# First half of a mixture's tokens routed and scattered inside the attention ahead of it

### What does this kernel compute?

```python
# layer 0, attention: 16 heads of 8, 77 keys
Q, K, V = heads(Q_decoder @ Wq + bq), heads(K_encoder @ Wk + bk), heads(V_encoder @ Wv + bv)
attn = softmax(einsum('bhqd,bhkd->bhqk', Q, K) / sqrt(D_K), axis=-1)
out = einsum('bhqk,bhkd->bhqd', attn, V) @ Wo + bo
# layer 0, mixture
probs = softmax(xf @ router_w.T, axis=-1)
topv, topi = top_k(probs, 2)
topv = topv / (topv.sum(axis=-1, keepdims=True) + 1e-09)
cw = (one_hot(topi, e) * topv[..., None]).sum(axis=1)
h = gelu(einsum('td,edh->teh', xf, w1), approximate=False)
y = einsum('teh,ehd->ted', h, w2)
out = einsum('te,ted->td', cw, y)
# around them
x = x + tanh(g_xattn[0]) * attention(layernorm(x), ctx_1024, ctx_1024)
x = x + tanh(g_ffn[0]) * mixture(layernorm(x))
```

### What was edited?

In layer 0 the routing of the first 16 batches moves into the attention's turns 13 to 33, in pieces: variance (12 batches in turn 14, four in turn 18), normalising (turns 15 and 19), router transposes (turns 16 to 19), logits (18 to 21), exponent (21), picking (22), placing (23), weights and tile experts (24), and scatters from turn 24 on, three a turn and five in the last. The last turns from 12 on are unrolled. The mixture then routes the second half alone. In layer 3 the same pieces, which lay in turns 17 to 21, are spread over turns 13 to 22, and the scatters of a turn come ahead of GpSimd's products in place of behind them. The weights of the experts leave `pick_experts` and become a function of their own.

```diff
-def head_attention(nc, m, sem, layer, w, clear):
+def head_attention(nc, m, sem, layer, w, r, clear):
...
+    EARLY = HBATCH - GB
+    ROUTE, LATE = EARLY + 2, HBATCH + 2
+    TRANSPOSE_STEPS = (ROUTE + 2, ROUTE + 3, ROUTE + 4, LATE + 1)
+    LOGITS_STEPS = tuple(t + 2 for t in TRANSPOSE_STEPS)
+    EXP = LOGITS_STEPS[-1]
+    PICK, PLACE = EXP + 1, EXP + 2
+    SCATTER = PLACE + 1
+    PER_STEP = 3
...
 # GpSimd, ahead of the products of the turn
+                    if routes and isinstance(b, int) and b >= SCATTER:
+                        if b == SCATTER:
+                            pool.wait_ge(m.scratch_cleared, 16 * (HALVES * SLOTS // (128 * SLOT_ROWS)))
+                            pool.wait_ge(s["route_ranked"], 1)
+                        for pair in range((b - SCATTER) * PER_STEP, 2 * HBATCH if b == B + 1 else (b - SCATTER + 1) * PER_STEP):
+                            nc.gpsimd.indirect_dma_start(m.sorted_x[0][:, :], bass.IndirectOffsetOnAxis(r.slot[:, 0, pair % 2, pair // 2:pair // 2 + 1], 0),
+                                                         r.xn[:, pair // 2, :], None).then_inc(m.scattered[layer][0], 16)
...
 # ScalarE, first in the turn
+                    if at is not None and at - 1 in TRANSPOSE_STEPS:
+                        g = TRANSPOSE_STEPS.index(at - 1)
+                        act.wait_ge(s["route_xt_in_psum"], g + 1)
+                        wait(act, s["route_logits"], g - 1)
+                        nc.scalar.copy(r.xts[:, g % 2 * GT:(g % 2 + 1) * GT], m.psum[:, 4, :]).then_inc(s["route_xts"], 1)
...
 # ScalarE, last in the turn
+                    if at in (ROUTE, LATE):
+                        lo, hi = (0, EARLY) if at == ROUTE else (EARLY, HBATCH)
+                        act.wait_ge(s["route_var"], 1 if at == ROUTE else 2)
+                        nc.scalar.activation(m.sd2[:, lo:hi], m.var2[:, lo:hi], ACT.Sqrt, bias=m.eps[:, 0:1]).then_inc(s["route_sd"], 1)
+                        preload(nc, m, ACT.Exp)
+                    if at == EXP:
+                        act.wait_ge(s["route_exp_wanted"], 1)
+                        nc.scalar.activation(r.probs[:, 0, :, :], r.probs[:, 0, :, :], ACT.Exp).then_inc(s["route_exp"], 1)
...
 # VectorE, between the masked keys and the softmax sum of the turn
+                    if at in (ROUTE, LATE):
+                        lo, hi = (0, EARLY) if at == ROUTE else (EARLY, HBATCH)
+                        dve.wait_ge(s["route_moments"], 1 if at == ROUTE else 2)
+                        variance_of_x(nc, m, dve, s["route_parts"], s["route_var"], lo, hi, 0 if at == ROUTE else 1, True)
+                    if at in (ROUTE + 1, LATE + 1):
+                        lo, hi = (0, EARLY) if at == ROUTE + 1 else (EARLY, HBATCH)
+                        rstd_of_x(nc, m, dve, s["route_sd"], s["route_rstd"], s["route_shift"], lo, hi, 0 if lo == 0 else 1, True)
+                        for n in range(lo, hi):
+                            ins = nc.vector.tensor_scalar(r.xn[:, n, :], m.x[:, n, :], m.rstd2[:, n:n + 1], m.shift2[:, n:n + 1], ALU.mult, ALU.add)
+                        ins.then_inc(s["route_xn"], 1)
+                    if at == PICK:
+                        dve.wait_ge(s["route_exp"], 1)
+                        pick_experts(nc, m, r, 0, link, s["route_picked"])
+                    if at == PLACE:
+                        dve.wait_ge(s["route_counts_read"], 2)
+                        place_in_slots(nc, m, r, 0, link, s["route_ranked"])
+                    if at == PLACE + 1:
+                        weigh_experts(nc, m, r, 0, link)
+                        expert_of_tiles(nc, m, r, 0, link, s["route_known"])
...
 # TensorE: logits and counts ahead of the output projection, router transposes last in the turn
+                        if at in LOGITS_STEPS:
+                            g = LOGITS_STEPS.index(at)
+                            pe.wait_ge(s["route_xts"], g + 1)
+                            for t in range(GB):
+                                mm = nc.tensor.matmul(m.psum[:, 7, 256 + (g * GB + t) * E0:256 + (g * GB + t + 1) * E0],
+                                                      r.xts[:, g % 2 * GT + t * S:g % 2 * GT + (t + 1) * S], m.router_t[:, :], start=True, stop=True)
+                            mm.then_inc(s["route_logits"], 1)
...
+                    if at in TRANSPOSE_STEPS:
+                        g = TRANSPOSE_STEPS.index(at)
+                        pe.wait_ge(s["route_xn"], 1 if g < PGROUPS - 1 else 2)
+                        wait(pe, pt_read[2], b)
+                        for t in range(GB):
+                            mm = nc.tensor.transpose(m.psum[:, 4, t * S:(t + 1) * S], r.xn[:, g * GB + t, :], m.ident[:, :])
+                        mm.then_inc(s["route_xt_in_psum"], 1)
...
 # sparse_experts
-    PLACED = 1 if layer == 3 else 0
+    PLACED = 1
...
 # latent attention
-        ROUTE = HBATCH + 1
-        SCATTER = ROUTE + 5
+        EARLY = HBATCH - GB
+        ROUTE, LATE = EARLY + 1, HBATCH + 1
+        TRANSPOSE_STEPS = (ROUTE + 2, ROUTE + 3, ROUTE + 4, LATE + 2)
+        RANK = LATE + 3
+        SCATTER = RANK + 2
```

More of the change, by code:

```diff
@@ L70, in pipeline, with pipeline4 @@
     step(n, 0, False, False, True)
-def pipeline4(eng, step, n=B):
+def pipeline4(eng, step, n=B, looped=None):
+    looped = n - 2 if looped is None else looped
     for i in range(-1, 4):
         step(i, i % 2, True, i >= 0, i >= 1, i >= 2)
-    with eng.Fori(0, (n - 6) // 2) as i:
+    with eng.Fori(0, (looped - 4) // 2) as i:
         step(i * 2 + 4, 0, True, True, True, True)
         step(i * 2 + 5, 1, True, True, True, True)
-    for i in range(n - 2, n + 2):
+    for i in range(looped, n + 2):
         step(i, i % 2, i < n - 1, i < n, i <= n, True)
@@ L111, in allocate @@
     m.shift = sb("x_shift", [S, B])
+    m.mean2_2, m.halves2, m.var2, m.sd2, m.rstd2, m.shift2 = (sb(f"x_second_{n}", [S, HBATCH]) for n in ("mean", "halves", "var", "sd", "rstd", "shift"))
     m.eps = sb("layernorm_eps", [128, 1])
@@ L305, in preload, with variance_of_x @@
     nc.scalar.activation(m.unused[:, column:column + 1], m.one[:, 0:1], func)
-def variance_of_x(nc, m, dve, parts_ready, var_ready, n=B):
-    even_mean, even_m2, odd_mean, odd_m2 = (m.moments[:, 0:n, c] for c in (1, 2, 4, 5))
-    mean2, halves, var = m.mean2[:, 0:n], m.halves[:, 0:n], m.var[:, 0:n]
+def variance_of_x(nc, m, dve, parts_ready, var_ready, lo=0, hi=B, before=0, second=False):
+    even_mean, even_m2, odd_mean, odd_m2 = (m.moments[:, lo:hi, c] for c in (1, 2, 4, 5))
+    if second:
+        mean2, halves, var = m.mean2_2[:, lo:hi], m.halves2[:, lo:hi], m.var2[:, lo:hi]
+    else:
+        mean2, halves, var = m.mean2[:, lo:hi], m.halves[:, lo:hi], m.var[:, lo:hi]
     nc.vector.tensor_tensor(mean2, even_mean, odd_mean, ALU.add).then_inc(parts_ready, 1)
@@ L315, in variance_of_x, with rstd_of_x @@
     nc.vector.tensor_tensor(var, even_m2, odd_m2, ALU.add).then_inc(parts_ready, 1)
-    dve.wait_ge(parts_ready, 3)
+    dve.wait_ge(parts_ready, before * 4 + 3)
     nc.vector.scalar_tensor_tensor(halves, halves, 0.25, halves, ALU.mult, ALU.mult).then_inc(parts_ready, 1)
-    dve.wait_ge(parts_ready, 4)
+    dve.wait_ge(parts_ready, before * 4 + 4)
     nc.vector.scalar_tensor_tensor(var, var, 1.0 / D, halves, ALU.mult, ALU.add).then_inc(var_ready, 1)
[L322 to L328, removed]
-def head_attention(nc, m, sem, layer, w, clear):
+def rstd_of_x(nc, m, dve, sd_ready, rstd_ready, shift_ready, lo=0, hi=B, before=0, second=False):
+    dve.wait_ge(sd_ready, before + 1)
+    if second:
+        rstd, shift, mean2, sd = m.rstd2[:, lo:hi], m.shift2[:, lo:hi], m.mean2_2[:, lo:hi], m.sd2[:, lo:hi]
+    else:
+        rstd, shift, mean2, sd = m.rstd[:, lo:hi], m.shift[:, lo:hi], m.mean2[:, lo:hi], m.sd[:, lo:hi]
+    nc.vector.reciprocal(rstd, sd).then_inc(rstd_ready, 1)
+    dve.wait_ge(rstd_ready, before + 1)
+    nc.vector.scalar_tensor_tensor(shift, mean2, -0.5, rstd, ALU.mult, ALU.mult).then_inc(shift_ready, 1)
+    dve.wait_ge(shift_ready, before + 1)
+def head_attention(nc, m, sem, layer, w, r, clear):
     over_heads = layer == 2
@@ L418, in step @@
                     nxt = 1 - par
+                    at = b if routes and isinstance(b, int) else None
+                    if at is not None and at - 1 in TRANSPOSE_STEPS:
[3 more added lines that the diff above has]
+                        nc.scalar.copy(r.xts[:, g % 2 * GT:(g % 2 + 1) * GT], m.psum[:, 4, :]).then_inc(s["route_xts"], 1)
                     if tail:
@@ L464, in _, with link @@
                 rstd_of_x(nc, m, dve, s["sd_ready"], s["rstd_ready"], s["shift_ready"])
+                count_links = [0]
+                def link(ins):
+                    count_links[0] += 1
+                    ins.then_inc(s["route_link"], 1)
+                    dve.wait_ge(s["route_link"], count_links[0])
                 def step(b, par, front, middle, back, tail):
                     nxt = 1 - par
```

(53 more changed lines are left out.)

99 lines of the change are left out of this document (57 added, 42 removed).

### What did one profiled run look like?

One profiled execution on the slowest core, in us unless ns is written; L12 is line 12 of the kernel. 1 busy time (PEld: TensorE's weight loads), 2 busy tenths in 40 slices (PEclk: granted clock), 3 DMA queues, 4 the chain that ended last, 5 costly groups with the idle time before them and its releaser, 6 DMA issues. The chain is left out here.

```text
span 1967.1 us, 32647 instructions
## 1 busy us (share of the span) xinstructions
PE 1545.4 (79%) x10543; PEld 1206.3 (61%) x10543; DVE 1079.9 (55%) x2413; ACT 674.8 (34%) x1661; POOL 782.4 (40%) x1037
## 2 busy tenths in 40 slices
PE   2999971499934786888887887899988888539996
PEld 2777751398923654666664445677777676438774
DVE  3676762022435977677676886555555544314454
ACT  1555530032313332444443333344453333201111
POOL 1454417501443344334433332444433565250334
PEclk9999975699975598999998998999998999669998
DMA  8000002366710000000000000000000000227652
GB/s 283 1 0 0 0 1 69 128 211 204 242 48 11 1 1 0 1 0 0 0 0 0 0 0 1 1 0 0 0 1 1 9 14 16 82 80 215 198 149 79
DMA packets 90854, 100.65 MB, mean 51 GB/s; under 512 B 11156, under 2 KB 73804, under 8 KB 90125
## 3 DMA queue, kind: packets, MB, share of 16 engines
q1 hardware_dynamic: 53490, 69.07, 11.1%
q0 software_dynamic: 8192, 16.79, 2.8%
q10 hardware_dynamic: 29083, 13.66, 2.4%
HBM read 70.92 MB, written 28.57 MB: 51 GB/s over the span
## 5 line engine op out<-in xcount | busy, mean ns | idle before, releaser
L399 POOL TENSOR_TENSOR exp_scores<-exp_scores,softmax_recip 128x308 f32<-128x308 f32 x256 | 181.6, 741 | 250.3 <-DVE softmax_recip L510 250.3
L1003 PE MATMUL psum<-sorted_transposed_ffn,tile_weights_ffn 128*128 128x256 f32 x736 | 193.3, 409 | 63.7 <-issue 34.5
L805 POOL DMA_INDIRECT gathered_rows_ffn<-sorted_y,slot_ffn x128 | 121.0, 946 | 300.3 <-DMA sorted_y<-expert_rows_ffn 212.2
L1003 PEld LDWEIGHTS psum<-sorted_transposed_ffn,tile_weights_ffn 128*128 128x128 f32 x736 | 141.3, 202 | 90.9 <-issue 37.3
L528 PE MATMUL psum<-identity,exp_scores 128*77 128x128 f32 x1024 | 155.0, 285 | 30.1 <-POOL exp_scores L399 27.1
L1652 POOL TENSOR_TENSOR exp_scores_xattn<-exp_scores_xattn,softmax_recip_xattn 128x1640 f32<-128x1640 f32 x32 | 93.5, 2923 | 202.5 <-DVE softmax_recip_xattn L1812 202.5
L528 PEld LDWEIGHTS psum<-identity,exp_scores 128*77 128x77 f32 x1024 | 115.3, 149 | 59.0 <-POOL exp_scores L399 44.9
L414 ACT COPY probs_transposed<-psum 77x512 f32<-77x512 f32 x192 | 112.2, 584 | 109.2 <-PE psum L528 106.8
L1012 PE MATMUL psum<-tile_weights_ffn,hidden_ffn 128*128 128x128 f32 x1104 | 142.6, 280 | 2.4 <-issue 2.4
L1012 PEld LDWEIGHTS psum<-tile_weights_ffn,hidden_ffn 128*128 128x128 f32 x1104 | 135.2, 197 | 3.0 <-issue 2.8
L599 PE MATMUL psum<-probs_transposed,v_padded 77*32 77x128 f32 x2048 | 128.9, 275 | 6.8 <-ACT probs_transposed L414 6.7
(11 more groups left out here) (333 smaller groups left out, 3360.6 us busy)
## 6 DMA issues: line engine op xcount, KB each, us to landing
tile_weights_ffn<-in_L_ffn_packed_dram SPq DMA_DIRECT2D x46, 512.0 KB
tile_weights_ffn<-in_L_ffn_packed_dram SPq DMA_DIRECT2D x46, 384.0 KB
sorted_rows_ffn<-sorted_x SPq DMA_DIRECT2D x92, 128.0 KB
sorted_y<-expert_rows_ffn ACTq DMA_DIRECT2D x92, 128.0 KB
sorted_x<-zeros SPq DMA_DIRECT2D x4, 1472.0 KB, 13.1
x_residual<-in_x_dram SPq DMA_DIRECT2D x4, 512.0 KB, 11.8
sorted_x<-xn_ffn,slot_ffn POOLq DMA_INDIRECT x128
gathered_rows_ffn<-sorted_y,slot_ffn POOLq DMA_INDIRECT x128
```

Of the source, the lines that this page charges most:

```text
L399: nc.gpsimd.tensor_tensor(e[:, par, heads, :], e[:, par, heads, :], rec.to_broadcast([S, HG, KC]), ALU.mult).then_inc(s["probs_ready"], 1)
L805: nc.gpsimd.indirect_dma_start(yg[:, n % 4, k, :], None, m.sorted_y[half][:, :], bass.IndirectOffsetOnAxis(slot[:, half, k, b:b + 1], 0)). ...
L1003: mm = nc.tensor.matmul(m.psum[:, 2 * (n % 2) + half, c * TILE:(c + 1) * TILE], w[:, n % DEPTH, at:at + 128], xst[:, n % 2, :], start=True ...
```

### How fast was the old version?

| What | Value |
|---|---|
| time, median of 3 runs (lowest, highest) | 1970.13 us (1967.01, 1972.39) |
| profiled execution: its time, its span | 1968.87 us, 1967.1 us |
| busy share of the span: TensorE, VectorE, GpSimd, ScalarE | 79%, 55%, 40%, 34% |
| mean granted TensorE clock (share of full) | 0.892 |
| GpSimd scatters of line 794 (second column of the page's groups) | 96, 961 ns each, 96.7 us idle before them |
| 16-head attention of layer 0: last VectorE instruction ends | 267.18 us |
| first scatter of mixture 0 starts | 298.00 us |

### What was predicted before the run?

Bounds: the 16-head attention's ring of VectorE, GpSimd and TensorE, then TensorE waiting for routing and scatters. 51 us gained, 33 lost, 3 gained by finer pieces: net 21 us, so 1949 us, range 1922 to 1977 us.

### Did it help?

Run time went down by 2.3%.

The changed kernel takes 1921.71 us (median of 8 runs, 1918.14 to 1922.87); the kernel before takes 1965.73 us on the same chips. The ratio is 0.9771 with a 95% interval of 0.9754 to 0.9787, so 45 us or 2.3% faster. The forecast was 1949 us, with 1922 us as the lower end of its range.

What follows compares the result with a forecast made beforehand.

Steps and rivals of the forecast that it cites:

- the finer pieces in the latent attention should bring 3 us at most: Latent attention of layer 3: cutting the routing work into finer pieces was to gain at most 3 us.
- Tiles earlier by 51 us: Mixture of layer 0: with the first half scattered beforehand, expert tiles were to end at 505 instead of 556 us.
- 28 TensorE instructions for a tile: Expert tiles of layer 0: 1020 instructions in 150 us, 28 a tile, gave 4.1 us a tile, 190 us for 46.
- 18 us were allowed for a cold clock and for held-up loads: Expert tiles of layer 0: 5 us added for the cold clock, 13 us for loads held up by second-half scatters.
- The attention longer by 33 us: 16-head attention of layer 0: routing pieces, scatters and table switches moved into it were to cost 33 us.
- 26 us were reckoned for VectorE, TensorE and the table switches: 16-head attention: VectorE 10, 4 and about 5 us, TensorE near 5 us, two table switches about 2 us.
- slightly overfill: 16-head attention: three scatters a turn, 3.75 us, were to slightly exceed GpSimd's 3.57 us wait for the softmax reciprocal.
- The other side: 16-head attention: stalls drop TensorE's clock in half the turns, adding 60 us or more, ending near 1980 us; slower 0.12.

### Why was the prediction wrong?

**The main cause of the gain is the latent attention of layer 3.** With its two edits alone, and layer 0 as before, the kernel took 1924.49 us against 1966.1 us, 41.6 us faster; the whole change beside it took 1919.93 us. The prediction had summed 51 us gained by earlier expert tiles, 33 us lost in the 16-head attention and 3 us gained by finer pieces, 21 us in all.

**The step that failed: "the finer pieces in the latent attention should bring 3 us at most".** No row of that stage stood behind it. Measured alone, the finer pieces brought 18 us, and the second edit there, scatters ahead of the products in GpSimd's turn, brought another 18 us; the sum has no term for it at all. The edits are cheap moves of the same work:
- GpSimd's three scatters (3.7 us) stood between its products and the keys of the next batch. In the turn looked at TensorE idled 2.2 us for the keys, its granted clock was 0.88 in place of 1.00, and its next 16 transposes took 3.38 us in place of 1.98 us. Behind the keys and ahead of the products the scatters fill a wait of GpSimd's: turns of 14.7 us became 12.2 us, 19.8 us over eight turns.
- VectorE's pieces stood at the end of its turn, ahead of the next maximum that TensorE's stream waits for. In the turn with the picking TensorE idled 3.1 and 2.5 us and its granted clock was 0.73. In front of the reciprocal, where VectorE otherwise idles 2.7 us for ScalarE's exponents, and cut over ten turns, they cost little: the eleven turns fell from 162.9 to 141.7 us, where eleven plain ones of 12.4 us take 136 us.

**Tiles earlier by 51 us: right in size, and that by luck.** From the start of the mixture to its last tile the trace has 239.1 us in place of 288.5 us, 49.4 us less. Two terms behind the 51 us were wrong and nearly cancelled. The prediction took 28 TensorE instructions for a tile, so 4.1 us a tile and 190 us for all 46. The trace of the kernel before has 26: in the 150 us that were counted VectorE copied out 39 tiles, 3.73 us apart in full flow, so 46 tiles are 172 us. And 18 us were allowed for a cold clock and for held-up loads; with tiles of 3.73 us from 337.9 us on the last would have ended at 509.5 us, and it ended at 548.3 us, 39 us later. Some 25 of these 39 us are one hole, between the copies of the first and the second tile (28.8 us apart). That hole is the work of the second half's scatters: with those held back until twelve tiles were done, TensorE was full from 350 us on and ran dry after they were issued, until they had ended. It is not the held-up loads that the prediction allowed for: the loads of the first six tiles had gone out by 319.5 us, and what came late were instructions of VectorE and ScalarE on results that TensorE had finished.

**The attention longer by 33 us: too small.** It grew by 41.5 us in the trace of the change. The turns with routing pieces grew by 20 us, where 26 us were reckoned for VectorE, TensorE and the table switches. The turns with scatters, the turn of the expert weights among them, grew by 13 us, where some 2 us of the sum were left for three scatters a turn that "slightly overfill" GpSimd's wait. The scatters after the last products cost 8 us, not 5. So layer 0's gain of 49 us was nearly all given back ahead of it: put beside the two latent edits, the early routing of layer 0 was worth 4.6 us, and with the latent attention left as it was nothing measurable (ratio 1.0, 0.9987 to 1.0014). The first half's scatters moved out of a place where they took 40 us of GpSimd's time into one where their turns and their tail took 21 us and the routing another 20. That the last turns are unrolled hardly costs anything by itself: the one unrolled turn ahead of the first piece took 6.91 us, against 6.85 us in the loop.

**The other side, a clock drop in half of the attention's turns that makes the kernel slower,** came in small: the granted clock fell to 0.81 to 0.83 in the 40 us around picking and placing and stood at 0.91 to 0.93 in the scatter turns. The loss is part of the 41.5 us.

The Trainium skill, page "TensorE: Matmul & The Clock Gate", section "Terms", calls a ratio of 4/8 half rate and 8/8 full rate. The trace agrees: the granted clock is 0.50 in the empty window at 360 to 370 us and 1.00 in full ones, as at 510 to 520 us.

### What carries over to other kernels?

Price every stage that a diff touches from a turn of its own timeline, also the stage that the change mentions second: here one turn would have shown TensorE waiting behind scatters. Count the tiles of a stage by an instruction that runs once in each, and not by dividing a total by a number of instructions that was never counted. Within an engine's turn the order decides: work for others first, work that nobody waits for into the gap where the engine itself waits. Work moved into a loop whose engines hand over to each other in a ring may cost there about what it saves elsewhere, as here (41.5 us for 49.4 us), unless it fits into a gap.

### What did the runs show of the hardware?

GpSimd's scatters held up engines that had no part in them. While one scatter went out each 1.26 us beside tile loads, VectorE and ScalarE started single instructions 8 to 24 us after their previous ones, with TensorE's results long finished, and SyncE's weight loads went out 19 to 29 us apart in the change and in the run with the scatters held back, some 10 us apart in the kernel before. This lasted until the scatters were out or a few us longer (404 to 443 us in the run with the scatters held back, whose last one ended at 437.5 us). The DMA engines were then busy 14 to 40% of the time in windows of 10 us. Gathers of the same size beside loads did not do this: at 500 to 530 us of the changed kernel TensorE was busy 10.00 us of each 10 us, with the DMA at 76 to 83%. But two gathers went out each 3.73 us there, with a wait between the pairs, so the lower rate may be what differs. In the 16-head attention, without any load, ScalarE's copy of the heads' output began 0.6 to 0.8 us after the turn's last scatter ended in six of the turns, as in this one (timeline of the changed kernel):

```profile
260.80 0.96 POOL L419 DMA_INDIRECT sorted_x<-xn_ffn,slot_ffn  x1 [0.30 <-issue]
...
262.45 0.37 ACT L457 ACTIVATE heads_out<-psum,L_bias_columns 128x128 f32<-128x128 f32 x1 [3.24 <-remote]
```

TensorE's product for that copy had ended at 260.42 us. In a turn without scatters the copy starts after 1.25 us of idle time, released by that product. In the latent attention the same scatters held up nothing (turns of 12.2 us). The Trainium skill, page "DMA: Bandwidth & Descriptors", section "Issuing engines are not separate DMA queues", says that transfers of all issuing engines run on the same 16 DMA engines and interleave. That bears on the loads, but with the engines mostly idle it does not explain late instructions of VectorE and ScalarE. What the late instructions wait for stays open: the traces name no releaser ("remote"), and spreading the second half's scatters over the tiles wasn't tried. It need not be a hand-over between engines: in the run with the scatters held back two of a tile's 16 products, which wait for no other engine, started after idle times of 1.0 us each (at 411.67 and 413.08 us, put down to "issue"). The profile lists the loading of the engines' instructions among the DMA queues (111 packets over the run of the changed kernel); whether that is held up behind scatters is a rival that no run tests.
